# Attention and mixture of experts: probabilities dealt among the downs of experts 1 to 3 and the halves of ups 5 and 6, with changes up to the first MoE

### What is the reference?

```python
# x: 2 x 512 x 128, f32
y  = clip(modulated_linear(x, cond) + bias)                 # L0_cond
q, k, v = projections(layernorm(y), nested widths)          # 8 heads of 16
a  = softmax(q @ k.T * 128**-0.5) @ v                       # 512 x 512 a head
x  = x + (a @ o_w_e + o_b_e, padded) + y                    # nested widths
kx = modulated_linear(x, cond).reshape(2, 512, 16, 8)       # L1_cond
s  = softmax(kx @ kx.T / sqrt(8)) @ kx                      # 16 x 16, inside one token
m  = modulated_linear(s, cond)
g  = softmax(m @ Wg + bg); top 2 of 8, normalised
x  = x + sum_e g_e * (gelu_tanh(m @ W1[e] + b1[e]) @ W2[e] + b2[e])   # hidden 512
```

### Which lines change?

Ahead of the first MoE: the transposed maxima lie side by side, so that one DMA moves a piece in place of two; `stack` can be issued by either engine, and ACT issues two of the transfers for batch 0; the fillers between the first scores are two for one, the sixth head's scores and fillers come before the wait for the first maxima, and later scores and probabilities are dealt anew; the last quarter of unit 0's `value_products` moves from DVE to POOL; `denominators(1)` and `reciprocals(1)` come later, and `attn_out(1)` one half later. In the middle rounds PE deals `prob_scores` singly or in pairs among the downs of experts 1 to 3 and the halves of ups 5 and 6; ACT's list follows: exponentials 0 to 5, `mix_exp`, half of Gelu 5, exponential 6, the other half, exponentials 7 to 11, half of Gelu 6, exponentials 12 and 13, the copy of values, the other half, exponentials 14 and 15, Gelu 7. For the last two units the lists are written anew in the same order.

```diff
@@ -121,7 +121,7 @@
         nmax = sb("nmax", [P, U, TU, H0])
         nmres = sb("nmres", [P, TU, H0])
         nparts = sb("nparts", [P, U, TU * 3 * H0], BF16)
-        nmT = sb("nmT", [3 * H0 * TU, 2, P], BF16)
+        nmT = sb("nmT", [3 * H0, 2, UT], BF16)
         pT = sb("pT", [P, NG, GROUP, NT, UT])
         rec = sb("rec", [P, TU, NG, GROUP])
         rbc = sb("rbc", [P, TU, NG, P])
...
@@ -244,7 +244,7 @@
 
         def value_steps(u, t):
 
-            return VALUE_STEPS * (t + 1) if u == 0 else VALUE_STEPS * TU + (u - 1) * TU + t + 1
+            return VALUE_STEPS * (t + 1) if u == 0 else VALUE_STEPS * TU - 1 + (u - 1) * TU + t + 1
 
         def mix_bank(u):
 
...
+                stack(sp, b, 0, 0)
                 sp.wait_ge(s["qmid_ok"], b + 1)
-                stack(b, 2, 0)
+                stack(sp, b, 2, 0)
                 sp.wait_ge(s["qparts_ok"], b + 1)
-                stack(b, 5, 0)
-                sp.wait_ge(s["kmid_ok"], b + 1)
-                stack(b, 1, 0)
-                stack(b, 3, 0)
+                stack(sp, b, 5, 0)
+                stack(sp, b, 0, 1)
+                if b:
+                    sp.wait_ge(s["kmid_ok"], b + 1)
+                    stack(sp, b, 1, 0)
+                    stack(sp, b, 3, 0)
                 sp.wait_ge(s["kparts_ok"], b + 1)
-                stack(b, 4, 0)
-                for g in range(1, PARTS):
-                    stack(b, g, 1)
+                for g, i in ((4, 0), (1, 1), (2, 1), (3, 1), (4, 1), (5, 1)):
+                    stack(sp, b, g, i)
 
             def minus_max(n):
 
                 u, heads, columns = piece_of(n)
                 rows = (columns.stop - columns.start) // TU
                 sp.wait_ge(s["nmT_ok"], n + 1)
-                for i in range(TU):
-                    sp.dma_start(qst[STACK:STACK + 3, heads, queries(u, i)], nmT[i * rows:(i + 1) * rows, n % 2, :]).then_inc(s[f"nm_ld{n}"], 16)
+                sp.dma_start(qst[STACK:STACK + 3, heads, queries(u)], nmT[0:rows, n % 2, :]).then_inc(s[f"nm_ld{n}"], 16)
 
             def store(u):
...
@@ -357,6 +356,8 @@
                 key_products(pool, TU - 1).then_inc(s["prod_ok"], 1)
 
             second_key_products(0)
+            pool.wait_ge(s["swei_ok"], 1)
+            value_products(pool, TU - 1, H1 // 2, H1 // 2).then_inc(s["last_values"], 1)
             second_key_products(1)
             for u in range(U):
...
@@ -446,7 +447,11 @@
 
                 u, heads, columns = piece_of(n)
                 pe.wait_ge(s["nparts_ok"], n + 1)
-                tr(PB[0:columns.stop - columns.start, piece_bank(n), 0:P // 2].bitcast(BF16), nparts[:, u, columns], identb[:, :]).then_inc(s["nm_t"], 1)
+                rows = (columns.stop - columns.start) // TU
+                for i in range(TU):
+                    here = slice(columns.start + i * rows, columns.start + (i + 1) * rows)
+                    last = tr(PB[0:rows, piece_bank(n), i * P // 2:(i + 1) * P // 2].bitcast(BF16), nparts[:, u, here], identb[:, :])
+                last.then_inc(s["nm_t"], 1)
 
             def prob_scores(u, half_heads):
...
@@ -518,7 +523,10 @@
                         pe.wait_ge(s["value_ok"], value_steps(u, t))
                     for r in range(summed(u)):
                         if u == 0 and r % (H1 // VALUE_STEPS) == 0:
-                            pe.wait_ge(s["value_ok"], value_steps(0, t) - VALUE_STEPS + r // (H1 // VALUE_STEPS) + 1)
+                            if t == TU - 1 and r:
+                                pe.wait_ge(s["last_values"], 1)
+                            else:
+                                pe.wait_ge(s["value_ok"], value_steps(0, t) - VALUE_STEPS + r // (H1 // VALUE_STEPS) + 1)
                         last = mm(PB[:, mix_bank(u), t * P:(t + 1) * P], wide[:, t, r, :], ident, start=(r == 0), stop=(r == summed(u) - 1), is_transpose=True)
                     last.then_inc(s["mix_t"], 1)
...
@@ -597,47 +605,51 @@
             pe.wait_ge(s["st_ld00"], 16 * PARTS)
             for h in range(GROUP):
                 max_scores(0, h)
-                keep_busy(1, PROBB + 1)
+                keep_busy(2, PROBB + 1)
             pe.wait_ge(s["st_ld01"], 16 * PARTS)
             max_scores(0, GROUP)
-            keep_busy(1, PROBB + 1)
+            keep_busy(2, PROBB + 1)
             pe.wait_ge(s["identb_ok"], 1)
             max_rows(0)
             max_scores(0, 5)
-            keep_busy(1, PROBB + 1)
+            keep_busy(2, PROBB + 1)
+            max_scores(0, 6)
+            keep_busy(2, PROBB + 1)
 
             def one_score(n):
 
                 max_scores(n // (H0 * TU), n // TU % H0, (n % TU,))
 
-            pe.wait_ge(s["nm_ld0"], 16 * TU)
-            for n in range(5):
-                one_score(12 + n)
-                if n == 0:
-                    pe.wait_ge(s["vaug_b"], 1)
-                if n == 4:
-                    max_rows(1)
-                prob_scores(0, (n,))
+            pe.wait_ge(s["vaug_b"], 1)
+            pe.wait_ge(s["nm_ld0"], 16)
+            one_score(14)
+            prob_scores(0, (0, 1))
+            one_score(15)
+            prob_scores(0, (2,))
+            one_score(16)
+            prob_scores(0, (3, 4))
+            max_rows(1)
+            one_score(17)
+            prob_scores(0, (5,))
+            one_score(18)
+            prob_scores(0, (6, 7))
+            one_score(19)
+            pe.wait_ge(s["nmT_ok"], 2)
             for n in range(3):
-                one_score(17 + n)
-                prob_scores(0, (5 + n,))
-            pe.wait_ge(s["nmT_ok"], 2)
-            for n in range(2):
                 one_score(20 + n)
                 values(0, 0, (n,))
-            pe.wait_ge(s["nm_ld1"], 16 * TU)
+            pe.wait_ge(s["nm_ld1"], 16)
             for n, half_heads in enumerate(((8, 9), (10,), (11, 12), (13,), (14, 15))):
-                one_score(22 + n)
+                one_score(23 + n)
                 prob_scores(0, half_heads)
-            for n in range(2):
-                one_score(27 + n)
-                values(0, 0, (2 + n,))
+            one_score(28)
+            values(0, 0, (3,))
             one_score(29)
             pe.wait_ge(s["oraw_ok"], 1)
+            one_score(30)
             values(0, 1, (0,))
-            one_score(30)
+            one_score(31)
             values(0, 1, (1,))
-            one_score(31)
             values(0, 1, (2, 3))
             keep_busy(2, PROBB + 1)
...
@@ -657,13 +669,12 @@
             values(1, 0)
             pe.wait_ge(s["oraw_ok"], NG + 1)
             values(1, 1)
-            denominators(1)
 
             pe.wait_ge(s["qmid_ok"], B)
             pe.wait_ge(s["qhi_ok"], B)
             mix_back(0)
             mix_out(0)
-            reciprocals(1)
+            denominators(1)
             gate_scores(0)
             pe.wait_ge(s["st_ld10"], 16 * PARTS)
...
@@ -696,6 +707,8 @@
                         if v is not None and i != PAUSE[u]:
                             max_scores(v, i + 1 if i < PAUSE[u] else i)
                         if u == 0 and i == 0:
+                            reciprocals(1)
+                        if u == 0 and i == 1:
                             attn_out(1)
                     if e == 2:
...
@@ -708,35 +721,51 @@
                     pe.wait_ge(s["K2_ok"], v)
                     max_rows(v + 1)
                 up(u, RING)
-                down(u, 1, 0)
-                down(u, 1, 1)
-                pe.wait_ge(s["init_ok"], u + 1)
-                if v is not None:
-                    pe.wait_ge(s[f"nm_ld{v + 1}"], 16 * TU)
-                    prob_scores(v, range(0, 4))
+                if v is None:
+                    down(u, 1, 0)
+                    down(u, 1, 1)
+                    pe.wait_ge(s["init_ok"], u + 1)
+                    up(u, RING + 1)
+                    down(u, 2, 0)
+                    down(u, 2, 1)
+                    up(u, RING + 2)
+                    down(u, 3, 0)
+                    down(u, 3, 1)
+                    up(u, RING + 3)
+                    if c is not None:
+                        mix_back(c)
                 else:
-                    up(u, RING + 1)
-                for p, first in enumerate((4, 7, 10, 13)):
-                    down(u, 2 + p // TU, p % TU)
-                    if v is not None:
-                        prob_scores(v, range(first, first + 3))
-                    elif p == TU - 1:
-                        up(u, RING + 2)
-
-                if v is not None:
+                    pe.wait_ge(s["init_ok"], u + 1)
+                    pe.wait_ge(s[f"nm_ld{v + 1}"], 16)
+                    prob_scores(v, (0, 1))
+                    down(u, 1, 0)
+                    prob_scores(v, (2, 3))
+                    down(u, 1, 1)
+                    prob_scores(v, (4, 5))
+                    up(u, RING + 1, (0,))
+                    prob_scores(v, (6,))
+                    up(u, RING + 1, (1,))
+                    prob_scores(v, (7,))
```

(130 more changed lines are left out.)

### Where does the old version spend its time?

How to read it: one execution, slowest core, us unless ns; L and a number is a source line. 1 busy time by engine, 2 the same in 40 slices (tenths; PEclk the granted TensorE clock), 3 DMA queues, 4 the chain that set the end, 5 groups by cost and what they waited for, 6 DMA issues and landing times.

```text
span 254.6 us, 4361 instructions
## 1 busy us (share of the span) xinstructions
PE 224.8 (88%) x1695; PEld 175.6 (69%) x1695; DVE 168.5 (66%) x343; ACT 142.4 (56%) x299; POOL 26.8 (11%) x25
## 2 busy tenths in 40 slices
PE   3987887899888887988999999889999699999995
PEld 3483643332754755776689869656998599989994
DVE  2549596746799989896933988779167887450122
ACT  4138802543186255478678465986777755666420
POOL 8310000000050001200001510000036000000000
PEclk9979985558999999999999999999999999999999
DMA  6900692000001700000000000000000000000000
GB/s 182 397 10 0 175 309 97 1 0 3 3 0 42 199 11 0 0 2 4 0 3 0 3 22 0 5 0 3 0 3 1 21 3 1 0 23 0 3 0 21
DMA packets 5489, 9.83 MB, mean 39 GB/s; under 512 B 790, under 2 KB 4446, under 8 KB 5214
## 3 DMA queue, kind: packets, MB, share of 16 engines
q1 hardware_dynamic: 5470, 9.56, 11.4%
HBM read 5.84 MB, written 0.52 MB: 25 GB/s over the span
## 4 chain that ended last, share of the span: by engine, by line
PE 61%; DVE 15%; ACT 14%; DMA 3%; issue 3%; SPq 2%; POOL 1%; DVEq 0%; ACTq 0%; POOLq 0%
PE PB L583 17%; PE PB L470 7%; DVE nmax L1034 6%; ACT pT L805 6%; PE PB L460 5%; PE PB L442 5%; PE PB L563 5%; PE PB L565 4%; PE PB L564 4%; ACT hT L875 3%; PE PB L522 2%; SPq L281 1%; POOL early L217 1%; PE PB L385 1%; PE PB L482 1%
## 5 line engine op out<-in xcount | busy, mean ns | idle before, releaser
L875 ACT ACTIVATE hT<-PB,early_in 128x256 f32<-128x256 f32 x128 | 50.9, 473 | 30.0 <-PE PB L565 29.8
L583 PE MATMUL PB<-w,hT 128*128 128x128 f32 x512 | 62.9, 275 | 0.0
L583 PEld LDWEIGHTS PB<-w,hT 128*128 128x128 f32 x512 | 60.2, 192 | 0.3
L1034 DVE TENSOR_REDUCE nmax<-PB 128x1 f32<-128x512 f32 x64 | 41.5, 685 | 15.2 <-PE PB L442 14.9
L805 ACT ACTIVATE pT<-PB 128x512 f32<-128x512 f32 x64 | 35.7, 595 | 17.8 <-PE PB L460 17.5
L563 PE MATMUL PB<-x2h,w1h 128*128 128x256 f32 x128 | 40.7, 318 | 3.3 <-ACT hT L875 3.0
L564 PE MATMUL PB<-x2l,w1h 128*128 128x256 f32 x128 | 35.8, 279 | 0.0
L565 PE MATMUL PB<-x2h,w1l 128*128 128x256 f32 x128 | 35.7, 279 | 0.0
L1169 DVE SCALAR_TENSOR_TENSOR xT<-PB,comb,xT 128x128 f32<-128x128 f32 x48 | 14.6, 346 | 30.0 <-PE PB L583 29.7
L442 PE MATMUL PB<-qkst 96*128 96x512 bf16 x64 | 28.1, 464 | 5.3 <-DVE nmax L1034 3.0
L460 PE MATMUL PB<-qkst 99*128 99x256 bf16 x128 | 26.6, 310 | 6.0 <-ACT pT L805 5.1
(11 more groups left out here) (139 smaller groups left out, 267.0 us busy)
## 6 DMA issues: line engine op xcount, KB each, us to landing
qkst<-parts SPq DMA_DIRECT2D x24, 128.0 KB, 2.4
hT<-in_w SPq DMA_DIRECT2D x1, 2048.0 KB, 10.3
w<-in_w SPq DMA_DIRECT2D x1, 2048.0 KB
late_in<-in_late SPq DMA_DIRECT2D x1, 718.0 KB, 6.3
xT<-in_xT SPq DMA_DIRECT2D x2, 256.0 KB, 3.5
out<-xT SPq DMA_DIRECT2D x4, 128.0 KB, 1.8
early_in<-in_early SPq DMA_DIRECT2D x1, 278.5 KB, 3.4
cond_in<-in_cond SPq DMA_DIRECT2D x1, 96.5 KB, 2.4
```

The costliest lines, as they stand in the source:

```text
L583: last = mm(PB[:, OUTB[e], t * P:(t + 1) * P], hT[:, k % RING, f, t * P:(t + 1) * P], w2[:, e, f, :], start=(f == 0), stop=(f == FT - 1))
L875: go(hT[:, k % RING, f, :], PB[:, HIDB + f // 2, (f % 2) * UT:(f % 2 + 1) * UT], ACT.Gelu_apprx_tanh, bias=early_in[:, EARLY["b1"]][:, e * ...
L1034: v_.tensor_reduce(nmax[:, u, i, h:h + 1], PB[:, MAXB + n % 2, :], AX.X, ALU.max, negate=True).then_inc(s["smax_red"], 1)
```

### What were the times without the change?

| | |
|---|---|
| median of 3 runs (lowest, highest) | 255.61 us (253.34, 256.36) |
| the profiled execution, its own time | 256.4 us |
| its span | 254.6 us |
| PE busy | 224.8 us (88%) |
| DVE busy | 168.5 us (66%) |
| ACT busy | 142.4 us (56%) |
| POOL busy | 26.8 us (11%) |
| the chain that ended last | PE 61%, DVE 15%, ACT 14%, DMA 3% |

### What was expected?

TensorE and ScalarE handing banks to each other bound the middle rounds, with ScalarE's table loads added: 255.6 + 13.4 lost there - 5 won ahead of the first MoE = 264.0 us, range 257.5 to 269.5.

### Did it help?

Change in run time: +6.5%.

The changed kernel takes 272.27 us (270.1 to 273.74, 4 runs) against 255.99 us for the kernel before on the same occasions (253.34 to 257.73, 4 runs): ratio 1.0649, 95% interval 1.0584 to 1.0714, slower. The profiled execution took 271.86 us with a span of 270.1 us. Forecast were 264 us (257.5 to 269.5). Executions of one kernel differ here by up to 3% with their mean granted clock, and the ratios with intervals are recorded for the faster executions alone.

A forecast was written before the change was run, and what follows sets the result against it.

The forecast's parts named there:

- Ten loads in a round, each 1.28 us: Middle rounds, ScalarE: ten changes of function where there were two, each loading a table, 12.8 us together.
- The price of a round, 6.7 us: Each middle round: mix_out starts near 140 us instead of 133.3, 6.7 us lost; 13.4 us in both.
- 28.0 us from the first of the loads: ScalarE from 111.69 us: loads 12.8, exponentials 8.7, Gelus 4.7, mix_exp 0.6, copies 1.2, ending at 139.7.
- The loads hiding in ScalarE's idle time: Middle rounds: loads mostly hidden, 2 us lost each, clock gives full 7: 252.6 us; faster by over 2% 0.05.
- 4 us from the clock: Ahead of the first MoE, 31.6 to 70.8 us: fewer gaps keep the clock above 0.70, 4 us gained.
- 1 from the product moved to GpSimd: Ahead of the first MoE: VectorE's product moved to GpSimd gains 1 us more.
- the 7.0 us that had been given as the most: 31.6 to 70.8 us: if the clock stays up, VectorE bounds the stretch, at most 7 us less.

### Why the prediction had the direction and fell short of the size

The main cause: dealing exponentials between halves of Gelus makes ScalarE load a table at every change of function, ten times in a middle round in place of twice. With Identity in place of Gelu for those halves, all order kept, the kernel took 251.90 us instead of 272.27; the 16 loads it saves are 20.5 us of ScalarE, and the two rounds became 20.0 us shorter. The forecast had this cause and the direction right and put too small a price on it.

- **Ten loads in a round, each 1.28 us: held.** The trace shows all ten, and between a load and its neighbours 0.03 us or less, but for one load that first waits 0.54 us for TensorE. The Trainium skill (ScalarE: Activation LUTs, "Table sets: the hidden batching unit") says to batch activations by table set, and that cheap functions such as identity lie in every set; the trace agrees, as Identity ran between exponentials without a load. The Trainium skill (ScalarE: Activation LUTs, "What ACT_TABLE_LOAD costs") adds a drain of about 1.38 us to each load's 1.283 us. The trace agrees on the load (1283 ns) and shows no such drain here; by the 2.66 us of that page of the Trainium skill the 16 loads would be an estimated 42.6 us, and 20.0 were measured.
- **The price of a round, 6.7 us: mis-sized, this is the step that failed.** ScalarE's list was summed up as if it never waited, 28.0 us from the first of the loads. It took 31.0 us (107.92 to 138.96): the work was summed rightly (28.2 us), and 2.8 us of waits for TensorE were left out. From its end to the mix_out matmul, which ends the mixing, 0.75 us passed, for which the sum allowed 0.3. That matmul came 10.3 us later in the round, and the rounds grew by 9.8 and 9.5 us: 19.3 in place of 13.4. That is 5.9 of the 8.3 us by which the forecast fell short.
- **Where those waits came from.** While ScalarE loaded tables TensorE stood still for 2.8 and 3.7 us, its clock fell from 2.4 to 1.2 GHz (granted 0.50), and the next eight down matmuls took 1.92 us in place of 1.06 just when ScalarE wanted scores. With filler matmuls in these waits, the loads kept, the clock stayed up, ScalarE waited 1.0 us in place of 2.8 and the kernel took 268.94 us; the two rounds were 3.4 us shorter. So the engine that waits made the bottleneck engine wait afterwards.
- **The loads hiding in ScalarE's idle time, named as the way to 252.6 us: did not happen.** ScalarE was busy 24.3 of 32.9 us before, but its idle time lay in short waits inside the exchange with TensorE and behind the exponentials, and the loads stand in the order of the list, ahead of what TensorE needs next.
- **Ahead of the first MoE, 4 us from the clock and 1 from the product moved to GpSimd: 3.8 in place of 5, near by luck, as both terms were off.** From the first scores to the end of unit 0's first residual the time fell from 38.5 us (31.61 to 70.10) to 31.5 (32.74 to 64.27), by the 7.0 us that had been given as the most; the clock was 1.00 in it, from 0.70. The first scores themselves came 1.1 us later, 0.8 of it between the normalised input and the scores (15.8 us before, 16.6 after), where two transfers are now issued by ScalarE; that these are the cause isn't shown, as the same stretch took 14.8 us in a trace without them and 14.8, 15.0 and 15.3 us in three others with them. And from the residual to the first round 2.0 us were lost. 0.8 of these lie in the move to GpSimd (last section). Another 1.1 lie between the mixing transposes and the first round, where `denominators(1)` and `reciprocals(1)` now stand. In the trace VectorE, which went from the maxima straight to normalising unit 1's attention before, now waits 0.92 us there for the matmuls of `reciprocals(1)` (L496); a run with these two put back was not made.

```profile
91.93 1.28 DVE nmax L1034 x2
93.21 0.59 DVE parts L1056
```
```profile
87.09 1.28 DVE L1076 TENSOR_REDUCE nmax<-PB 128x1 f32<-128x512 f32 x2
89.30 0.69 DVE L1098 TENSOR_TENSOR parts<-early,PB 128x512 f32<-128x512 f32 x1 [0.92 <-PE PB L496]
```

The 3.8 us are the difference of two single traces. The first down of expert 0 stood at 107.15 us before and, in four traces of kernels with the whole early change, at 102.40 to 104.99; with only the fillers added to the kernel before it stood at 104.54. With the early change and the middle rounds of the kernel before, the whole kernel took 254.47 us (253.22 to 254.81), against 252.89 to 259.53 of the kernel before beside it, so the runs don't settle how much the early part gains.

- **The sum mended:** 255.6 + 19.3 - 3.8 = 271.1 us, against 272.27 measured.
- **The dealing alone is no loss.** From the first round's down of expert 0 to that of round 2, with Identity in place of those Gelus, 96.9 us pass (104.62 to 201.51), with the order of before 98.1 us (early change kept) and 98.2 us (the kernel before), so the dealing gains some 1.2 us. Up to the mixing transposes of round 2 it is only 0.6 us, as the sixteen downs at 201.51 ran at a low clock in that trace (granted 0.71 from 201.5 to 203.5 us; 2.40 us in place of 1.78). The whole kernel takes 251.90 us (248.87 to 254.08) so and 254.47 (253.22 to 254.81) with the old order of the rounds; where the rest of that difference comes from stays open.

### What carries over to other kernels?

Before two streams of activations are interleaved on ScalarE, count the changes of function and put 1.28 us on each; here 16 of them cost 20 us, with what they did to the clock, and the interleaving itself won some 1.2 us. If the bottleneck engine holds buffers of TensorE while it does something else, add what the fallen clock does to TensorE's next pieces; a sum of one engine's list without its waits is a lower bound. A function that needs no other table, as Identity here, adds no load. Where function changes must stay, they should cost least where the other engines have work that doesn't need ScalarE; no run here tried that.

### What did the runs show of the hardware?

A product on GpSimd slows the same product on VectorE. The tile written by unit 0's value products, first before (all four on VectorE), then after (three on VectorE, one on GpSimd); the columns of durations are least, median and most in ns:

```profile
L224 DVE TENSOR_TENSOR wide<-early x4: 1217/1218/1224, 82.2 to 85.6; 128x1024 f32<-128x1024 f32 x4
```
```profile
L224 DVE TENSOR_TENSOR wide<-early x3: 1214/1227/3152, 76.4 to 80.6; 128x1024 f32<-128x1024 f32 x3
L224 POOL TENSOR_TENSOR wide<-early x1: 3172/3172/3172, 76.4 to 76.4; 128x1024 f32<-128x1024 f32 x1
```

VectorE's product beside GpSimd's took 3152 ns in place of 1218 (3154 and 3155 in three other traces), so three products and the help of GpSimd need 5.43 us (76.36 to 81.79) where four on VectorE alone needed 4.63 (82.19 to 86.82). The Trainium skill (GPSIMD Engine Reference, "Key points") tells of contention of the two engines where VectorE's instruction has two inputs in SBUF; the trace agrees, as this product has two.

The clock can also fall in one execution and not in another where the programs are alike. In the runs with Identity and with the old rounds, whose instructions up to the first round are those of the changed kernel, sixteen mixing transposes took 3.64 us (at 79.72 and 80.06 us by the chain), in the changed kernel's profiled execution 1.98 (at 81.85); the granted clock was 0.53 from 80.0 to 83.4 us in the run with Identity and 1.00 from 80.0 to 84.0 us in the changed kernel. So single traces of this kernel differ by some 1.7 us there, and a change of that size is not read from one of them.
